# Token ids spread by a product, layer-norm scaling split over two engines, one causal mask of four on ACT and GpSimd, in a three-layer language model kernel

### What is the reference?

```python
# tower: x (32, 256) ids; D = 128, V = 256, 8 heads of 16, 2 layers
x = embed[tokens] + pos
for i in range(2):
    h = ln(x) ; q, k, v = h @ wq + bq, (h @ wk + bk) / sqrt(16), h @ wv + bv
    k, v = causal_conv(basis, k), causal_conv(basis, v)      # 256 taps for each head
    gates = relu(<v (x) k, gate_k> + gate_b) ** 2 + 1e-5     # one for each token and head
    o = q @ cumsum(gates * v (x) k) / (cumsum(gates) + 1e-5)
    x = x + (o / max(norm(o), 1e-5)) @ wo + bo
    x = x + gelu(ln(x) @ ff1 + b1) @ ff2 + b2
h = ln(x) @ out_k + out_b                                    # (32, 256, 256)
# attention without softmax: 16 heads of 64
y = layernorm(h); h = h + concat(q_h @ (k_h.T @ v_h) / 8) @ W_o.T
# MLP, integer weights / 127, 768 hidden
y = layernorm(h); h = h + (silu(y @ wg.T) * (y @ wu.T)) @ wd.T
```

### Which lines change?

Five things change. The ids are loaded once, as one row on one partition, copied to fp32r by DVE and spread over the partitions by a product with a row of ones; `hot` reads them from PSUM, and the partition's number is made by GpSimd. The loads are recut: table and positions are two loads, the identity comes with columns, and columns is second in SP's queue. In `xn` DVE scales the first two of four tiles and ACT the other two, with a shift that DVE makes ahead. In `mask` DVE does three of the four banks; ACT copies the fourth to SBUF and GpSimd zeroes its upper part there with a select. ORDER, its banks and KEEP_BUSY are new (86 constant products before, 73 after, and the constant is 0 and no longer 1).

```diff
...
-    ("hot", 0, 0, 0), ("q_bias", 0, 0, 0, 7), ("q_high", 0, 0, 0), ("q_add", 0, 0, 0), ("q_low", 0, 0, 0),
-    ("hot", 1, 0, 0), ("look", 0, 0, 0, 4), ("look", 1, 0, 0, 3), ("kv_bias", 0, 0, 0, 2), ("embed", 0, 0, 0),
-    ("stats", 0, 0, 0), ("kv_high", 0, 0, 0), ("embed", 1, 0, 0), ("pow", 0, 0, 0), ("kv_add", 0, 0, 0),
-    ("xn", 0, 0, 0), ("turn", 0, 0, 0, 3), ("stats", 1, 0, 0), ("pow", 1, 0, 0), ("high", 0, 0, 0), ("low", 0, 0, 0),
-    ("kv_low", 0, 0, 0), ("q_parts", 0, 0, 0), ("q", 0, 0, 0, 1), ("kv", 0, 0, 0, 7), ("xn", 1, 0, 0),
-    ("kv", 0, 0, 1, 5), ("q_out", 0, 0, 0), ("kv_out", 0, 0, 0), ("turn", 1, 0, 0, 3), ("kv_out", 0, 0, 1),
-    ("conv", 0, 0, 0, 0, 7), ("conv", 0, 0, 1), ("f1_bias", 0, 0, 0, 1), ("conv_out", 0, 0, 0),
...
+    ("ids", 0, 0, 0), ("kv_high", 0, 0, 0), ("spread", 0, 0, 0, 0), ("ids", 1, 0, 0), ("spread", 1, 0, 0, 1),
+    ("hot", 0, 0, 0), ("look", 0, 0, 0, 2), ("hot", 1, 0, 0), ("look", 1, 0, 0, 3), ("embed", 0, 0, 0),
+    ("stats", 0, 0, 0), ("kv_bias", 0, 0, 0, 4), ("embed", 1, 0, 0), ("stats", 1, 0, 0), ("pow", 0, 0, 0),
+    ("xn", 0, 0, 0), ("pow", 1, 0, 0), ("turn", 0, 0, 0, 5), ("xn", 1, 0, 0), ("turn", 1, 0, 0, 6),
+    ("kv_low", 0, 0, 0), ("high", 0, 0, 0), ("low", 0, 0, 0), ("high", 1, 0, 0), ("q_bias", 0, 0, 0, 7),
+    ("kv", 0, 0, 0, 0), ("kv_add", 0, 0, 0), ("kv", 0, 0, 1, 1), ("low", 1, 0, 0), ("kv", 1, 0, 0, 2),
+    ("kv", 1, 0, 1, 3), ("kv_out", 0, 0, 0), ("kv_out", 0, 0, 1), ("conv", 0, 0, 0, 5, 4), ("conv", 0, 0, 1),
+    ("f1_high", 0, 0, 0), ("q_high", 0, 0, 0), ("f1_low", 0, 0, 0), ("q_low", 0, 0, 0), ("q", 0, 0, 0, 6),
+    ("bias", 0, 0, 0), ("q", 1, 0, 0, 0), ("conv_out", 0, 0, 0), ("conv_out", 0, 0, 1), ("bias", 1, 0, 0),
...
-KEEP_BUSY = {("q_bias", 0, 0, 0): 18, ("turn", 0, 0, 0): 7, ("q", 0, 0, 0): 7, ("av", 1, 0, 0): 4,
-             ("unit", 1, 0, 0): 12, ("wo", 1, 0, 0): 3, ("f1", 1, 0, 1): 1, ("f1", 1, 0, 2): 1, ("kv", 1, 1, 0): 1,
-             ("sum", 0, 1, 0): 4, ("unit", 0, 1, 0): 5, ("state", 1, 1, 0): 1, ("turn", 0, 3, 0): 3,
-             ("f1", 0, 1, 0): 3, ("turn", 0, 4, 0): 12, ("head", 0, 0, 0): 2, ("f2", 1, 1, 0): 1,
-             ("gram", 0, 1, 0): 1}
+KEEP_BUSY = {("spread", 0, 0, 0): 5, ("look", 0, 0, 0): 1, ("turn", 0, 0, 0): 4, ("turn", 1, 0, 0): 2,
+             ("q_bias", 0, 0, 0): 1, ("f1_bias", 0, 0, 0): 1, ("wo", 0, 0, 0): 2, ("sum", 1, 0, 0): 4,
+             ("turn", 0, 1, 0): 10, ("unit", 1, 0, 0): 4, ("conv", 0, 1, 0): 7, ("state", 1, 1, 0): 2,
+             ("wo", 0, 1, 0): 1, ("turn", 0, 3, 0): 5, ("f1", 0, 1, 0): 3, ("f1", 0, 1, 3): 1, ("turn", 0, 4, 0): 14,
+             ("head", 0, 0, 0): 4, ("f1", 1, 1, 2): 1, ("t1", 0, 0, 0): 1}
...
-    ident = spare_room.take("ident", [P, P])
+    number = sb("number", [P, VC])
+    zeros = spare_room.take("zeros", [P, P])
+    one_row = sb("one_row", [1, P], F32R)
     minus_half = spare_room.take("minus_half", [P, J])
     ones = sb("ones", [P, P])
...
-    table = room.take("table", [P, (VC + C) * D])
...
-    ids = [room.take(f"ids{s}", [P, TOK], I32) for s in range(STREAMS)]
+    embed = room.take("embed", [P, VC, D])
+    pos = room.take("pos", [P, C, D])
+    ids = regions[0].again().take("ids", [1, STREAMS, TOK], I32)
+    row_room = regions[1].again()
...
-        load_ids(sp, 0)
+        sp.dma_start(ids[:], a["token_ids"].unsqueeze(0)).then_inc(ids_in, 16)
+        sp.dma_start(columns[:], a["columns"]).then_inc(columns_in, 16)
         sp.dma_start(raw_kvq[:], a["raw_kvq"]).then_inc(raw_in, 16)
-        load_ids(sp, 1)
         sp.dma_start(taps[:].rearrange("p h t -> p (h t)"), a["taps"]).then_inc(taps_in, 16)
...
+        pool.iota(number[:], [[P, VC]], base=0, channel_multiplier=1, allow_small_or_imprecise_dtypes=True)\
+           .then_inc(pool_begun, 1)
...
+        elif step == "mask":
+
+            pool.wait_ge(att_copied, mask_at[s, l, j])
+            scores_of_pair = att[uses.place["att", s, l, j]][:, :, PAIR * MASKED:, :]
+            pool.affine_select(scores_of_pair, scores_of_pair, [[0, 2], [0, PAIR], [1, P]], ALU.is_ge, 0.0,
+                               base=1 - P, channel_multiplier=1).then_inc(att_selected, 1)
+
         elif step == "bias":
...
-            pool.wait_ge(xn_made[s], J // 2 * (l + 1))
+            pool.wait_ge(xn_made[s], 2 * l + 2)
+            pool.wait_ge(ln_act[s], 2 * l + 1)
...
-        if step == "hot":
+        if step == "ids":
+
+            dve.wait_ge(ids_in, 16)
+            dve.tensor_copy(ids_row[s][:], ids[:, s, :]).then_inc(prep, 1)
+
+        elif step == "hot":
 
             if s == 0:
-                dve.wait_ge(columns_in, 16)
-            dve.wait_ge(ids_in[s], 16)
+                dve.wait_ge(pool_begun, 1)
+            dve.wait_ge(pe_begun, pe_begun_at["spread", s])
             for v in range(VC):
-                dve.tensor_scalar(hot[s][:, v, :], ids[s][:], number[:, v:v + 1], None, ALU.is_equal)\
-                    .then_inc(begun, 1)
+                dve.tensor_scalar(hot[s][:, v, :], bank("ids", s)[:], number[:, v:v + 1], None, ALU.is_equal)\
+                    .then_inc(prep, 1)
 
         elif step == "embed":
 
-            dve.wait_ge(table_in, 32)
-            dve.wait_ge(p_look, s + 1)
...
             dve.wait_ge(ln_rstd[s], l + 1)
-            for j in range(J):
+            dve.scalar_tensor_tensor(out=shift[s][:], in0=mv[s][:, J // 2:J, 0], scalar=-1.0,
+                                     in1=rstd[s][:, J // 2:J], op0=ALU.mult, op1=ALU.mult).then_inc(xn_made[s], 1)
+            for j in range(J // 2):
                 ins = dve.tensor_scalar(xn[s][:, j, :], x[s][:, j, :], mv[s][:, j, 0:1], rstd[s][:, j:j + 1],
                                         ALU.subtract, ALU.mult)
-                if j % 2 == 1:
-                    ins.then_inc(xn_made[s], 1)
+            ins.then_inc(xn_made[s], 1)
 
         elif step == "low":
...
-            for g in range(PAIRS_A):
+            for g in range(MASKED):
...
-        act.dma_start(table[:], a["table"]).then_inc(table_in, 16)
-        act.dma_start(columns[:], a["columns"]).then_inc(columns_in, 16)
-        act.dma_start(ident[:], a["ident"]).then_inc(table_in, 16)
+        act.dma_start(embed[:].rearrange("p v d -> p (v d)"), a["embed"]).then_inc(embed_in, 16)
+        act.dma_start(pos[:].rearrange("p c d -> p (c d)"), a["pos"]).then_inc(pos_in, 16)
         act.dma_start(masks[:], a["masks"]).then_inc(masks_in, 16)
...
+        elif step == "xn":
+
+            act.wait_ge(xn_made[s], 2 * l + 1)
+            for j in range(J // 2, J):
+                ins = act.activation(xn[s][:, j, :], x[s][:, j, :], ACT.Identity,
+                                     bias=shift[s][:, j - J // 2:j - J // 2 + 1], scale=rstd[s][:, j:j + 1])
+            ins.then_inc(ln_act[s], 1)
+
...
+        elif step == "mask":
+
+            if l == 0:
+                for n in range(STREAMS):
+                    act.wait_ge(x_step[n], 1)
+            uses.wait_free(act, ("att", s, l, j))
+            act.wait_ge(p_qk[s], 2 * J * l + PAIRS_A * j + MASKED + 1)
+            act.activation(att[uses.place["att", s, l, j]][:, :, PAIR * MASKED:, :],
+                           bank("qk", s, l, j, MASKED)[:].rearrange("p (n r t) -> p n r t", n=2, r=PAIR), ACT.Copy)\
+                .then_inc(att_copied, 1)
 
...
+        if step == "spread":
+
+            pe.wait_ge(prep, prep_at["ids", s])
+            pe.matmul(claim(pe, "ids", s)[:], one_row[:], ids_row[s][:], start=True, stop=True).then_inc(pe_begun, 1)
+
...
-                ins = pe.transpose(out[:, P * j:P * j + P], xn[s][:, j, :], ident[:])
+                    pe.wait_ge(*((xn_made[s], 2 * l + 2) if j == 0 else (ln_act[s], 2 * l + 1)))
+                ins = pe.transpose(out[:, P * j:P * j + P], xn[s][:, j, :], ident)
             ins.then_inc(p_xT[s], 1)
...
-            pe.wait_ge(att_made[s], 2 * J * l + PAIRS_A * (j // 2) + PAIRS_A)
+            pe.wait_ge(att_made[s], MASKED * (2 * l + j // 2 + 1))
+            pe.wait_ge(att_selected, mask_at[s, l, j // 2])
...
-                pe.matmul(bank(*name)[:, 0:P], ones[:], ones[:], start=True, stop=True)
+                pe.matmul(bank(*name)[:, 0:P], zeros[:], zeros[:], start=True, stop=True)
...
```

More of the change, by code:

```diff
@@ L49 @@
 PAIRS_A = HEADS // PAIR
+MASKED = PAIRS_A - 1
 GK_SLOTS, ATT_SLOTS = 2, 2
-START_UP = ("hot", "look", "kv_high", "kv_low", "kv_bias", "kv_add", "q_high", "q_low", "q_bias", "q_add", "q_parts",
+START_UP = ("ids", "spread", "hot", "look", "kv_high", "kv_low", "kv_bias", "kv_add", "q_high", "q_low", "q_bias", "q_add", "q_parts",
             "gate_spread", "f1_high", "f1_low", "f1_bias", "f1_add", "head_high", "head_low", "head_bias", "head_add")
@@ L70 @@
[L70 to L84, removed]
@@ L95 @@
[L95 to L109, removed]
@@ new lines @@
+    ("gate", 0, 0, 0, 2), ("gate_mul", 0, 0, 0), ("conv", 1, 0, 1), ("q_out", 1, 0, 0), ("qk", 0, 0, 0, 4, 3, 6, 1),
```

(105 more changed lines are left out.)

216 lines of the change are left out of this document (107 added, 109 removed).

### What did one profiled run look like?

How to read it: one execution, slowest core, us unless ns; L and a number is a source line. 1 busy time by engine, 2 the same in 40 slices (tenths; PEclk the granted TensorE clock), 3 DMA queues, 4 the chain that set the end, 5 groups by cost and what they waited for, 6 DMA issues and landing times.

```text
span 266.5 us, 5585 instructions; the slowest of 8 cores (264.3 to 266.5 us)
## 1 busy us (share of the span) xinstructions
PE 243.8 (91%) x2274; PEld 212.0 (80%) x2274; DVE 160.0 (60%) x419; ACT 85.4 (32%) x160; POOL 55.3 (21%) x47
## 2 busy tenths in 40 slices
PE   8399899987999999789888999999999999999992
...
GB/s 105 318 324 341 334 74 2 0 2 0 2 2 2 10 150 2 0 2 1 0 2 0 0 2 2 2 0 0 2 4 0 2 0 4 0 0 2 39 39 79
DMA packets 3848, 12.37 MB, mean 46 GB/s; under 512 B 496, under 2 KB 1648, under 8 KB 3184
## 3 DMA queue, kind: packets, MB, share of 16 engines
...
## 4 chain that ended last, share of the span: by engine, by line
PE 69%; DVE 19%; DMA 4%; issue 3%; POOL 2%; POOLq 1%; ACT 0%; DVEq 0%; ACTq 0%
PE ps L1566 8%; PE ps L1460 8%; PE ps L1461 7%; PE ps L1462 7%; DVE att L686 5%; DMA columns<-in_columns 4%; PE ps L1581 4%; PE ps L1071 3%; PE ps L1511 3%; PE ps L1527 3%; PE ps L853 3%; PE ps L831 2%; PE ps L937 2%; PE ps L832 2%; PE ps L833 2%
## 5 line engine op out<-in xcount | busy, mean ns | idle before, releaser
L520 POOL TENSOR_TENSOR rstd<-var,minus_half 128x4 f32<-128x4 f32 x10 | 10.2, 1018 | 103.9 <-DVE var L606 103.8
L1622 PE MATMUL ps<-ones 128*128 128x128 f32 x172 | 24.4, 292 | 3.2 <-DVE m L696 1.7
L1622 PEld LDWEIGHTS ps<-ones 128*128 128x128 f32 x172 | 22.4, 205 | 4.7 <-issue 3.4
L1283 POOL TENSOR_TENSOR hids_low<-hid,hids_high 128x512 fp32r<-128x512 f32 x12 | 15.5, 1300 | 37.2 <-ACT hids_high L1449 37.2
L686 DVE TENSOR_TENSOR att<-ps,masks 128x512 f32<-128x512 f32 x32 | 19.8, 681 | 2.3 <-PE ps L992 2.3
L1071 PE MATMUL ps<-w_f,wide 128*128 128x128 f32 x128 | 16.4, 278 | 0.4 <-issue 0.3
L1071 PEld LDWEIGHTS ps<-w_f,wide 128*128 128x128 f32 x128 | 15.3, 192 | 1.9 <-issue 1.1
L1364 DVE TENSOR_TENSOR hid<-silu,ps 128x512 f32<-128x512 f32 x12 | 8.1, 686 | 11.1 <-PE ps L1566 5.2
L613 DVE TENSOR_SCALAR xn<-x,mv,rstd 128x128 f32<-128x128 f32 x40 | 12.3, 369 | 4.1 <-POOL rstd L520 3.9
L826 ACT ACTIVATE wide<-ps,columns 128x512 f32<-128x512 f32 x16 | 10.6, 688 | 10.6 <-PE ps L833 10.5
L1264 POOL TENSOR_TENSOR brstd<-bvar,minus_half 128x4 f32<-128x4 f32 x4 | 4.0, 1009 | 47.8 <-DVE bvar L1302 47.8
...
## 6 DMA issues: line engine op xcount, KB each, us to landing
...
out<-bxn SPq DMA_DIRECT2D x4, 256.0 KB, 2.4
...
```

Source lines behind the costliest of these rows:

```text
L1283: pool.tensor_tensor(hids[1][:, halves, :], hid[:, half, :], hids[0][:, halves, :].bitcast(F32), ALU.subtract).then_inc(hid_low[s], 1)
L1622: pe.matmul(bank(*name)[:, 0:P], ones[:], ones[:], start=True, stop=True)
```

### What were the times without the change?

| what | value |
|---|---|
| median of 3 runs (lowest to highest) | 269.42 us (268.99 to 283.04) |
| time of the profiled execution | 268.59 us |
| its span, slowest core (8 cores: 264.3 to 266.5) | 266.5 us |
| granted TensorE clock, mean of the slowest core | 0.982 |
| TensorE products busy | 243.8 us (91%) |
| TensorE weight loads busy | 212.0 us (80%) |
| DVE busy | 160.0 us (60%) |
| ACT busy | 85.4 us (32%) |
| GpSimd busy | 55.3 us (21%) |
| constant products (L1622), busy | 24.4 us |

### Faster or slower?

The kernel now needs 3.4% less time.

The changed kernel takes 259.72 us (median of 4 runs, 258.77 to 261.20) against 269.21 us (median of 4 runs). The ratio is 0.966, with a 95% interval of 0.960 to 0.972. The kernel is faster by 3.4%, or 9.3 us.

What follows compares the result with a forecast made beforehand. TensorE was taken to bound the kernel from about 30 us on, with its one deep hole at the start. Sum: 269.4 - 6 (start) - 3 (tower) = 260.4 us, range 254 to 266.5 us.

Steps and rivals of the forecast that it cites:

- the term for the start: Ahead of the first convolution: earlier lookup and half of xn on ACT, put at 6 us less.
- the one for the tower: In the tower: DVE sheds 12.8 us of masks and xn, of which 3 us were counted as gain.
- The lookup begins near 7 us, and the start is worth 6 us.: At the start: lookup 4 to 5 us sooner than columns let anything begin; start put at 6 us less.
- The last small load, columns, is what the start waits for.: At the start: the chain waits until 11.2 us for columns, behind larger loads.
- Half of xn on ACT takes 0.7 us off each norm.: Ahead of the first convolution: half of xn going to ACT takes 0.7 us off each of two chains.
- DVE sheds 12.8 us, and 3 us of that count.: In the tower: one of four masks and half of xn leave DVE, 12.8 us; 3 us counted, TensorE having little idle time.
- The rival, a late fourth mask.: In the tower: eight fourth masks each delay TensorE by 1.4 us, 11 us back, 274.4 us; no separate chance given.
- Attention and MLP give nothing.: In the attention and MLP stages: full of TensorE work, so no gain was counted.

### Why was the prediction right, and where it was off?

Forecast were 260.4 us, with 254 to 266.5, and a 74% chance of faster by over 2%. Measured were 259.7 us, 3.4% faster. The sum came out within 1 us partly by luck: the term for the start was too large, the one for the tower too small, and the two errors cancelled.

The main cause is in two parts of like size. First, the lookup no longer waits for a broadcast load of the ids. With only that product undone, two 256 KB loads in its place, the kernel took 264.95 us, 5.2 us more than the changed one, and the lookup began at 9.3 us in place of 5.5. Second, the new order together with the mask split takes waits of TensorE out of the tower and of what follows. With the whole start undone and order and splits kept, the kernel still took 264.2 us, about 5 us less than before, and TensorE's idle time behind the first convolution product was 6.8 us against 11.9 in the kernel before. Neither the splits nor the order win alone: with the new start, the old order and both splits the kernel took 280.1 us, and with the new start, the new order and all masks on DVE 273.3 us.

- **"The lookup begins near 7 us, and the start is worth 6 us."** The lookup began at 5.5 us, 6.5 us before the old one, as embed landed after 2.8 us. The term itself was mis-sized: undoing the start in the changed kernel cost 4.5 us, and putting it alone into the old kernel won 3.2 us at layer 0's output projection. There a product that prepares a bias stood behind both lookups, and DVE, which had to take its result first, sat idle for 3.7 to 5.0 us before it could add the positions (median 12.6 us; 9.4 in the changed kernel).
- **"The last small load, columns, is what the start waits for."** The chain of the kernel before named it. It was true there, but it was not the cause: with columns second in its queue behind one broadcast load it still landed after 9.7 us, and after 2.6 us with a 4 KB load in that one's place. The broadcast loads were the cause.
- **"Half of xn on ACT takes 0.7 us off each norm."** Too much: ACT takes 0.49 us for a tile where DVE takes 0.37 us or less, and DVE makes a shift first (0.16 us). Putting xn back on DVE cost 4.0 us, or 0.4 us for each of ten norms. So for one norm it was counted too high, and for the eight norms behind the start it was left out of the sum but for DVE's relief.
- **"DVE sheds 12.8 us, and 3 us of that count."** DVE's busy time fell by 8.9 us, from 160.0 to 151.1. The splits and the order were worth about 5 us with the old start. The step that failed is to price the splits by DVE's relief in an unchanged order: in the old order they did not win 3 us but cost 12.3 us at the tower's last output projection. What counted in the new order was which engine frees a bank and when. The fourth mask goes to ACT, so the bank that the next score products share comes free beside DVE's masks. Taken back, it cost 13.6 us: TensorE waited 1.9 and 1.0 us in layer 0's attention, and from the first convolution product to layer 0's output projection its clock stood at the lower level of 1.2 GHz for 14.7 us in place of 1.6 (medians of 8 cores).
- **Not in the sum at all: GpSimd holds DVE up.** In the kernel before five DVE operations on each core took about 1 us longer than their like while GpSimd worked, 6.0 us in all. The norm chain of stream 1 in layer 0, first DVE and then GpSimd, from the kernel before:

```profile
61.15 0.19 DVE L705 TENSOR_TENSOR yy<-y 128x32 f32<-128x32 f32 x1
...
61.82 1.27 DVE L705 TENSOR_TENSOR yy<-y 128x32 f32<-128x32 f32 x1
```

```profile
60.79 1.02 POOL L520 TENSOR_TENSOR rstd<-var,minus_half 128x4 f32<-128x4 f32 x1 [35.19 <-DVE var L606]
61.78 1.26 POOL L528 TENSOR_TENSOR x<-x,rows 128x512 f32<-128x512 f32 x1
```

  The same operation takes 0.19 us and, started just behind GpSimd's bias add, 1.27 us, as long as that add. In the changed kernel this excess fell from 6.0 us to between 1.7 and 3.9 us on a core, and it rose to between 9.1 and 10.5 us with the new start, the splits and the old order. How much of the gain is this alone was not isolated by a run. Nor is it gone. On the slowest core of the changed kernel two adds of GpSimd meet the preparation of the k and v weights, first DVE, then GpSimd and TensorE:

```profile
16.10 1.52 DVE L590 SCALAR_TENSOR_TENSOR w_kv0l<-raw_kvq,columns,w_kv0h 128x256 fp32r<-128x256 f32 x1
17.54 1.48 DVE L590 SCALAR_TENSOR_TENSOR w_kv1l<-raw_kvq,columns,w_kv1h 128x256 fp32r<-128x256 f32 x1
```

```profile
16.06 2.68 POOL L554 TENSOR_TENSOR x<-x,rows 128x512 f32<-128x512 f32 x2 [0.58 <-DMA raw_late<-in_raw_late]
```

```profile
19.73 0.36 PE L884 MATMUL ps<-w_kv0h,xT0h 128*128 128x256 f32 x1 [2.09 <-DVE w_kv1l L590]
```

  On four of the eight cores the two DVE operations took 0.47 to 0.48 us each; there the wait before that product was 0.3 us or less. The Trainium skill, "SBUF — State Buffer", section "Who interferes with whom", says that a DVE instruction with two SBUF inputs contends with a GpSimd instruction that reads SBUF, and that whoever comes second is blocked, not slowed; the 1.27 us agree. They differ in one place: beside GpSimd's power on 128x4, which also reads SBUF and spans 1.02 us by the profile, the same DVE operation at 61.15 us took its usual 0.19 us.
- **The rival, a late fourth mask.** It was priced at 1.4 us for GpSimd's pass and 274.4 us in all. The select took 0.64 us, and no wait of TensorE in the tower ended with it, in the new order or in the old. In the old order GpSimd was at other work when a copy came, but TensorE waited for DVE's norm chain (4.3 us): the selects had pushed a weight preparation on GpSimd from 87 us to 111 us, into that chain, and the time was 280.1 us. So a danger of the splits was real, but by another way than the one priced.
- **"Attention and MLP give nothing."** From the tower's last output projection to the last product of the MLP the changed kernel gained another 1.3 us, 9.2 after 7.9. TensorE's idle time there was 2.3 to 2.6 us in every kernel with the new order and 4.4 and 4.6 us in the kernel before and in the one with the new start, the splits and the old order, so the gain came with the order. Which step of it was not looked for.
